# A small vision network on one core: the entry into its neighbourhood attention in another order

## The diff under test

Five things move, and no product of the attention is added or left out:

- VectorE scales the queries of image 0 inside `experts(0, 1)`, between the output bias of part 3 and the weighing of part 2, and no longer behind the norm of image 1.
- VectorE masks pair 0 ahead of the normed rows of image 1 and pair 1 directly behind them, then copies the turned rows. The values' bias of image 0 follows the reciprocal of pair 0; both adds of the output bias move into the loop, to v = 4.
- In VectorE's loop the reciprocal of pair v - 1 stands ahead of image 1's queries (now at v = 2).
- The keys of image 1 go to bank 7. Line 1004's wait for the scaled queries goes from the keys to the projected values of image 1, which write bank 0, and the first `values` waits for the keys, since it writes bank 7.
- TensorE drops the seven idle products before the first scores, has nine instead of six after them, and runs the scores of pair 2 directly behind the turn of image 1's rows, ahead of its queries and keys. ScalarE takes the keys of image 1 behind the exponentials of pair 1, not of pair 0.

```diff
@@ ScalarE @@
-                    act.activation(img(kf[:, a], im), bank(0 if im else 4)[:, HALF * a:HALF * a + HALF], ACT.Identity,
+                    act.activation(img(kf[:, a], im), bank(7 if im else 4)[:, HALF * a:HALF * a + HALF], ACT.Identity,
...
-                if v == 0:
+                if v == 1:
                     keys(1)
@@ TensorE @@
                 for w in range(2):
-                    if im and w:
-                        pe.wait_ge(q_sb, 4)
                     for a in range(2):
-                        last = pe.matmul(bank(0 if im else 3 + w)[:, HALF * a:HALF * a + HALF], w_qk[:, 2 * w + a], img(xt, im),
+                        last = pe.matmul(bank(7 * w if im else 3 + w)[:, HALF * a:HALF * a + HALF], w_qk[:, 2 * w + a], img(xt, im),
...
             def projected_values(im):
                 if im:
-                    pe.wait_ge(k_sb, 4)
+                    pe.wait_ge(q_sb, 4)
...
             def values(v):
                 im, heads = pair(v)
+                if v == 0:
+                    pe.wait_ge(k_sb, 4)
...
             projected_values(0)
-            keep_warm(7, 1)
             scores(0)
             scores(1)
             pe.wait_ge(comb, 3 * IMAGES)
-            keep_warm(6, 7)
+            keep_warm(9, 7)
             turn(2, 1)
+            scores(2)
             turned(2, 1)
             queries_keys(1)
             pe.wait_ge(v_sb, 1)
             for v in range(IMAGES * HEAD_PAIRS):
-                if v + 2 < IMAGES * HEAD_PAIRS:
+                if v and v + 2 < IMAGES * HEAD_PAIRS:
                     scores(v + 2)
@@ VectorE @@
+                if f == 0 and im == 1:
+                    queries(0)
                 combine(f, im, 2)
                 combine(f, im, 3)
...
             norm(2, 1)
-            queries(0)
+            dve.wait_ge(load["rpb"], 16)
+            masked_scores(0)
+            normed_rows(2, 1)
+            masked_scores(1)
+            turned(2)
+            inverse_sums(0)
             values_biased(0)
-            normed_rows(2, 1)
-            for im in range(IMAGES):
-                xb, src = with_bias(im)
-                mark(dve.tensor_tensor(xb, src, pr_b, ALU.add))
-            dve.wait_ge(load["rpb"], 16)
-            for v in range(IMAGES * HEAD_PAIRS):
+            for v in range(2, IMAGES * HEAD_PAIRS):
                 masked_scores(v)
-                if v == 0:
-                    turned(2)
-                if v == 1:
+                inverse_sums(v - 1)
+                if v == 2:
                     queries(1)
-                if v >= 1:
-                    inverse_sums(v - 1)
                 if v == 3:
                     values_biased(1)
-                if v >= 2:
-                    probs_copy(dve, 2 * (v - 2) + 1)
+                if v == 4:
+                    for im in range(IMAGES):
+                        xb, src = with_bias(im)
+                        mark(dve.tensor_tensor(xb, src, pr_b, ALU.add))
+                probs_copy(dve, 2 * (v - 2) + 1)
```

More of the change, by code:

```diff
@@ L1547, in experts @@
                     normed_rows(7, 0)
+                if f == 0 and im == 1:
+                    queries(0)
                 combine(f, im, 2)
                 combine(f, im, 3)
-            router_top(0, 0)
-            experts(0, 0)
-            experts(0, 1)
             pr_b = row("pr_b").unsqueeze(1).to_broadcast([P, TPI, CH])
@@ L1605, in attended @@
                    .then_inc(resid, 1)
+            router_top(0, 0)
+            experts(0, 0)
+            experts(0, 1)
             norm(2, 1)
-            queries(0)
-            values_biased(0)
-            normed_rows(2, 1)
-            for im in range(IMAGES):
-                xb, src = with_bias(im)
-                mark(dve.tensor_tensor(xb, src, pr_b, ALU.add))
-            dve.wait_ge(load["rpb"], 16)
-            for v in range(IMAGES * HEAD_PAIRS):
+            dve.wait_ge(load["rpb"], 16)
[4 more added lines that the diff above has]
+            inverse_sums(0)
+            values_biased(0)
+            for v in range(2, IMAGES * HEAD_PAIRS):
                 masked_scores(v)
-                if v == 0:
-                    turned(2)
-                if v == 1:
+                inverse_sums(v - 1)
+                if v == 2:
                     queries(1)
-                if v >= 1:
-                    inverse_sums(v - 1)
                 if v == 3:
                     values_biased(1)
-                if v >= 2:
-                    probs_copy(dve, 2 * (v - 2) + 1)
+                if v == 4:
[3 more added lines that the diff above has]
+                probs_copy(dve, 2 * (v - 2) + 1)
             inverse_sums(IMAGES * HEAD_PAIRS - 1)
```

## What the kernel has to compute

```python
qkv = x @ qkv_w.T + qkv_b
q, kk, v = (qkv[0], qkv[1], qkv[2])
k_nb = kk[:, :, ni][:, :, :, :, nj]
attn = jnp.einsum('bnijd,bniajcd->bnijac', q * scale, k_nb)
attn = attn + jnp.transpose(bias, (0, 1, 3, 2, 4))[None]
attn = jax.nn.softmax(attn.reshape(b, nh, h, w, k * k), axis=-1)
out = jnp.einsum('bnijac,bniajcd->bnijd', attn, v_nb)
out = out @ proj_w.T + proj_b
```

## Baseline

| what | us |
|---|---|
| three runs | 303.6, 306.26, 306.68 |
| median of the runs | 306.26 |
| the profiled execution, its own time | 304.53 |
| its span, first to last instruction | 302.7 |
| VectorE enters the norm of image 1, `norm(2, 1)` | 159.84 |
| TensorE's first scores of the attention | 161.51 |
| TensorE's scores of pair 4, the first of image 1 | 174.14 |
| TensorE's last values of the attention end | 191.70 |

### Its profile

How to read it: one execution, slowest core, us unless ns; L and a number is a source line. 1 busy time by engine, 2 the same in 40 slices (tenths; PEclk the granted TensorE clock), 3 DMA queues, 4 the chain that set the end, 5 groups by cost and what they waited for, 6 DMA issues and landing times.

```text
span 302.7 us, 4945 instructions
## 1 busy us (share of the span) xinstructions
PE 273.8 (90%) x1746; PEld 136.3 (45%) x1746; DVE 227.1 (75%) x624; ACT 154.3 (51%) x337; POOL 121.6 (40%) x79
## 2 busy tenths in 40 slices
PE   6999999999999997889996899999989979799792
PEld 2433222222222442245563678655556544466461
DVE  3328999999999999775849666557675474886955
ACT  2166664556456443727662777667514664234250
POOL 4002999999999977442000535100010000002002
PEclk9999999999999999999999999999999999989999
DMA  5993000000000000050000000000000000000000
GB/s 154 313 369 155 0 0 1 2 1 0 2 1 0 2 0 2 6 202 1 2 0 2 2 0 2 2 0 3 0 0 2 1 3 0 0 2 0 10 2 9
DMA packets 5290, 9.50 MB, mean 31 GB/s; under 512 B 2721, under 2 KB 3425, under 8 KB 5010
## 3 DMA queue, kind: packets, MB, share of 16 engines
q1 hardware_dynamic: 5266, 9.19, 9.2%
HBM read 9.06 MB, written 0.13 MB: 30 GB/s over the span
## 4 chain that ended last, share of the span: by engine, by line
PE 53%; DVE 30%; issue 9%; ACT 4%; POOL 3%; DMA 1%; DVEq 0%; POOLq 0%
DVE arena L1355 12%; PE ps L912 6%; PE ps L897 6%; PE ps L1162 4%; DVE arena L1342 4%; DVE x L1470 3%; PE ps L786 3%; PE ps L712 3%; PE ps L828 2%; PE ps L1065 2%; PE ps L834 2%; PE ps L675 2%; PE ps L927 2%; PE ps L1052 2%; PE ps L669 2%
## 5 line engine op out<-in xcount | busy, mean ns | idle before, releaser
L430 POOL TENSOR_TENSOR arena<-arena 128x1024 f32<-128x1024 f32 x31 | 72.5, 2357 | 13.2 <-DVE arena L1355 13.1
L1355 DVE TENSOR_TENSOR_SCAN arena<-ps,arena 128x1024 f32<-128x1024 f32 x32 | 72.5, 2281 | 0.4 <-ACT ps L518 0.4
L518 ACT ACTIVATE ps<-ps,aneg 128x510 f32<-128x510 f32 x64 | 39.5, 656 | 28.6 <-PE ps L786 28.5
L396 POOL TENSOR_TENSOR rstd<-ve,mhalf 128x2 f32<-128x2 f32 (+1 forms) x14 | 10.6, 756 | 105.0 <-DVE ve L1265 97.2
L786 PE MATMUL ps<-arena 32*128 32x510 f32 x128 | 36.5, 635 | 3.5 <-DVE arena L1342 2.8
L544 ACT ACTIVATE arena<-ps,cols 128x256 f32<-128x256 f32 x64 | 25.5, 473 | 14.4 <-PE ps L899 13.7
L1342 DVE TENSOR_TENSOR arena<-ps,arena 128x1024 f32<-128x1024 f32 x26 | 31.2, 1202 | 0.7 <-PE ps L792 0.7
L792 PE MATMUL ps<-arena 32*128 32x512 f32 x104 | 29.1, 634 | 0.0
L834 PE MATMUL ps<-idle 128*128 128x512 bf16 x93 | 25.3, 382 | 0.0
L1470 DVE SCALAR_TENSOR_TENSOR x<-ps,ww,x 128x64 f32<-128x64 f32 x86 | 17.9, 277 | 9.0 <-PE ps L927 8.9
L1162 PE MATMUL ps<-xt,arena 64*128 64x256 f32 x64 | 18.0, 416 | 3.8 <-DVE arena L1676 3.8
(11 more groups left out here) (198 smaller groups left out, 532.2 us busy)
## 6 DMA issues: line engine op xcount, KB each, us to landing
arena<-in_w SPq DMA_DIRECT2D x5, 512.0 KB, 5.6
bias<-in_rpb SPq DMA_DIRECT2D x1, 1408.0 KB, 9.8
w<-in_w SPq DMA_DIRECT2D x2, 512.0 KB, 7.1
arena<-in_w SPq DMA_DIRECT2D x1, 1024.0 KB, 11.3
arena<-in_w_conv SPq DMA_DIRECT2D x1, 576.0 KB, 3.9
w_bc<-in_w_bc SPq DMA_DIRECT2D x1, 512.0 KB, 6.3
c<-in_c SPq DMA_DIRECT2D x1, 336.0 KB, 5.5
arena<-in_spread SPq DMA_DIRECT2D x1, 256.0 KB, 6.5
```

The costliest lines, as they stand in the source:

```text
L430: pool.tensor_tensor(hc[:, i % HC_SLOTS], states[i % STATE_SLOTS], c_all, ALU.mult).then_inc(hc_done, 1)
L518: act.activation(a, a, ACT.Exp, scale=aneg[:, q:q + 1]).then_inc(exp_done, 1)
L1355: dve.tensor_tensor_scan(h, decay_banks(i).rearrange("p s l -> p (s l)"), h, 0.0, ALU.mult, ALU.add).then_inc(scan_done, 1)
```

## Measured

New time over old: 0.9873, so faster.

| | before | changed |
|---|---|---|
| median, 12 runs each | 306.3 us | 302.2 us |
| lowest to highest | 303.31 to 308.0 | 300.77 to 302.8 |
| ratio, 95% interval | | 0.9873 (0.9847 to 0.9898) |
| span of the profiled execution | 302.7 | 300.7 |
| image 0's queries to pair 4's scores | 18.21 | 14.34 |

Faster, by 1.27% of the time, where 1.15% was forecast. The last two lines count from TensorE's start on image 0's queries, 155.93 before and 155.91 now, so that they compare one stretch of the program and nothing else.

The account below looks back on a forecast made before the run. The prediction took a relay of queue orders into the attention, mostly not necessary work, to bound the entry. Pair 4's scores move from 174.14 to 170.6, gaining 3.5 us: 305.4 - 3.5 = 301.9 us, range 299.5 to 304.7.

Parts of the forecast that it names:

- Queries of image 0 early: VectorE before image 1's norm: queries ready 157.05, cost 0.87 us, cover 0.25 us; what lies beyond goes onto the path.
- VectorE's order: Entry of the attention: pair 0 masked from 160.59, image 1's rows at 161.88, image 1 with TensorE at 164.10, 0.5 us earlier.
- Queries and keys in two banks, and TensorE alone from there: TensorE from 164.10: queries and keys back to back, only own work of 6.47 us, pair 4 at 170.6, gain 3.5 us.
- the first two rivals: Entry: only the early 1.6 us arrive, 303.8 us, chance 0.20; or the change does nothing, 305.4 us, chance 0.07.
- The reciprocals ahead: VectorE, image 1's entry: pair 0's reciprocal at 164.0, no longer behind image 1's queries; GpSimd done at 165.6.
- The adds beside GpSimd: Output bias adds at pair 4 beside GpSimd's normalisation: cost taken as 0, or 0.56 us if GpSimd stands still.
- the nearest row: VectorE's multiplies at line 1363: 845 ns beside GpSimd, twin 679, so VectorE paid 0.17 us.
- the prediction's own signs of being wrong: VectorE's weighing after 158.2, TensorE idle before turns of pairs 0, 1 or 3, normalisation over 1.4 us, clock under 1.00 before 194.
- The sum of 2.9 us: Gain by the skill's contention rule if GpSimd yields to the adds: 3.5 - 0.56 = 2.9 us.
- After the attention, all moves by the gain: Behind the attention: engine order unchanged, so the whole chain moves by 3.5 us.
- The fourth rival: Behind the attention: TensorE's clock fall at 264 doesn't come, saving at most 1.5 us, 300.4 us; chance 0.10.
- The third rival: Entry: TensorE's clock falls to half through the 6.47 us of work to pair 4, 308.4 us; chance 0.05.

Follow-up runs that it names:

- filled gaps: Idle products put into four gaps of TensorE behind the attention: median 303.66 us on the kernel before, 301.35 us on the changed kernel.
- the run with the rows first: Changed kernel with the normed rows of image 1 ahead of the masking of pair 0: 305.02 us, one run.
- the adds at pair 2: Changed kernel with both adds of the output bias at pair 2, behind image 1's queries, in place of pair 4: 302.5 us.
- the run with the late queries: Changed kernel with image 0's queries scaled behind the norm of image 1, as before: 304.58 us, one run.
- bank 7 alone: Kernel before with image 1's keys in bank 7 and the waits this moves, without the new order: 303.74 us; 302.2 us with filled gaps.

## Afterwards

### Why the prediction was right, point by point

- **The number.** 301.9 was forecast and 302.2 measured, a gain of 3.5 us worked out and 4.1 between the medians. That the number came so near is in part luck. The middle that I took off from, 305.4, lies 0.9 under the median of the twelve runs, 306.3. And both medians hold falls of the clock for which the sum has no term: by the lowest levels with filled gaps they stand for 306.3 - 303.5 = 2.8 us before and 302.2 - 299.9 = 2.3 now, so that they nearly cancel. What bears out the mechanism are the marks.
- **Queries of image 0 early.** Worked out: ready at 157.05, cover 0.25. Measured: 157.08 to 157.96, 0.20 left. Undone by itself it costs 1.88 of the 3.87 us, because all that follows hangs on the first scores. Such prices don't add up: the undoing of bank, queries, order of rows and reciprocals costs 1.65, 1.88, 0.9 and 2.1 one by one, more than the whole gain.
- **VectorE's order.** Worked out: first masking 160.59, rows 161.88, image 1 with TensorE at 164.10. Measured: 160.62, 161.87, 164.02.
- **Queries and keys in two banks, and TensorE alone from there.** Worked out: 6.47 us of own work, every wait met earlier. Measured: no gap, 170.25 - 164.02 = 6.23, so the first two rivals, by which a wait takes the place of those removed, didn't come. The term was 0.24 too long. Queries and keys took 1.83 from start to start, as image 0's had before (155.93 to 157.76); the 1.92 of the sum is the length that the chain of waits gives for image 0's, not a distance of two starts. The values of image 1 took 0.67 in place of 0.75, which was a guess, since a wait followed them before. The two turns took 0.96 and 0.97 in place of 1.01 and 1.00; later turns of the changed kernel keep 1.00 (171.05 to 172.05), and why these two are shorter isn't shown. With it, and image 1 with TensorE 0.08 earlier, the gain at pair 4 is 3.87 in place of 3.5.
- **The reciprocals ahead.** I gave them no price of their own. The run with them late shows 2.1 us at the turn of pair 0: without them TensorE doesn't have only its own work.
- **The adds beside GpSimd.** I took 0 with a bound of 0.56; it was 0.16, and on the path: the turn of pair 3 came 3.96 us behind pair 4's scores in place of 3.80. My reading of the nearest row, that VectorE is the one to pay, failed: the normalisation took 1.52 us. So two of the prediction's own signs of being wrong came, a normalisation over 1.4 us and an idle TensorE before the turn of pair 3 (0.30 us), and both mean this term alone. The rule of the Trainium skill that I weighed (GPSIMD Engine Reference, section 8) says that the two engines contend when a VectorE instruction has two SBUF inputs, and the trace agrees (1.52 us in place of 1.36). The sum of 2.9 us beside it was mine, with GpSimd standing still for both adds, and was too low.
- **After the attention, all moves by the gain.** This holds for the order and not for the execution: of 3.72 us at the attention's end the profiled one kept 2.0. The fourth rival came, the fall at 264 being gone (worth 1.05 us, where at most 1.5 was worked out), together with a fall in the involution that I hadn't thought of (2.7 us). Both kernels' times lie at levels (before 303.3 to 304.5 and 306.1 to 308; changed 300.8 to 300.9 and 302 to 302.8), and the granted clock goes with them: its mean over an execution of the changed kernel is 0.992 to 0.993 in the five runs at the lower level and 0.985 to 0.990 in the seven others.
- **The third rival** didn't come in the profiled execution of the changed kernel, but four variants of it met its mechanism, each behind a gap of TensorE between 0.8 and 2.4 us, one of them (the reciprocals) losing 4.9 us at pair 4 in all, more than the whole gain of 3.87. What I held against it, that gaps of 0.97 us had left 1.00 before, was a weak ground: a gap of 0.80 us was followed by a fall in the run with the rows first.

### What to carry to other kernels

Where a stage is entered through a relay of engines, find for each link whether data or only the order of a queue holds it, and add up the bottleneck engine's own work from the point where nothing else can hold it: that sum was right within 0.24 us of 6.47. A wait removed in the order of one engine pays in full only if the next in line is removed too (at the attention's end: bank 1.24 us, order 2.06, both 3.72). And price a gap of TensorE by what may come of the clock behind it: filling four gaps behind the attention took 2.8 us off the median with the adds at pair 2 (302.5 to 299.67), but only 0.9 with the adds at pair 4 (302.2 to 301.35), where three of four executions still had a lower granted clock than the fourth.

### What the runs showed of the hardware that I had not expected

- **The length of a gap didn't tell whether the clock falls.** The same gap of 1.91 us, from 261.17 to 263.08 before and from 260.14 to 262.05 in the changed kernel, was followed by 0.50 in the one and by 1.00 in the other. The longest gap of the study in the entry, 2.55 us in the run with the late queries, was followed by 1.00 up to 195. The changed kernel fell at 220 behind a gap of 0.40 us and inside one of 0.51, and bank 7 alone with filled gaps at 231.8 behind one of 0.31. And executions of one program come out with a fall or without: the changed kernel with filled gaps had a mean granted clock of 0.998 in one of four and of 0.991 to 0.992 in three. What decides it stays open here.
- **When VectorE reads two operands from SBUF beside GpSimd, the one that started later paid, in the rows of this case.** In the changed kernel the adds started first (172.48, GpSimd 172.64): adds 0.46 us, normalisation 1.52 in place of 1.36 (though the second add began at 172.66, 0.02 us behind GpSimd, and took its usual 0.28). With the adds at pair 2 GpSimd was first (165.93, the adds 166.53): adds 1.11, normalisation 1.36. The multiplies of line 1363, 845 ns against 679, fit the second, and so does a subtraction at line 1402 of the kernel before: begun at 278.58, 0.13 us behind a GpSimd product, it took 0.64 us, and its twin at 264.73, beside no GpSimd product, 0.19. Four cases are no proof of the rule.
- **Scores of two pairs issued in one block overlap, and the first pair comes out with the second.** The eight products of pairs 0 and 1 took 0.99 us in the run with the late queries and VectorE's masking of pair 0 began 1.02 us behind their start; the four products of pair 4 alone took 0.87 in the changed kernel, and its masking began 0.90 behind.
